# Cross attention inside a decoder layer: value matmuls in four 32-column strips over pairs of row tiles

## The chip, the cores and the metric

The kernel runs on one core of a Trainium2 chip. The metric is the time of one execution on the device, in microseconds (us). A core has engines that each work through a queue of their own in order: TensorE (PE in the rows, with its weight loads as PEld), VectorE (DVE), ScalarE (ACT), GpSimd (POOL) and SyncE (SP, which here only starts transfers). They wait for each other through semaphores. An instruction that waits holds up everything behind it in its queue.

## The reference

One decoder layer on `x` of 4 batches, 2048 rows, 512 columns: causal self-attention with a linear bias, then cross attention over 154 context rows with 16 heads of 32 columns, then a mixture of 8 small experts; after each a residual addition and a layer normalisation. The part that the change touches is this:

```python
x = _layernorm(x + self_attention(x))
...
v = (ctx @ Wv.T).reshape(N, -1, H, D)      # H = 16 heads, D = 32
k = (ctx @ Wk.T).reshape(N, -1, H, D)
q = (x @ Wq.T).reshape(N, Sq, H, D)
scores = jnp.einsum('nqhd,nkhd->nhqk', q, k)
scores = jnp.where(mask == 0, NEG, scores)
attn = softmax(scores / sqrt(D), axis=-1)
out = jnp.einsum('nhqk,nkhd->nqhd', attn, v).reshape(N, Sq, E)
x = _layernorm(x + out @ Wo.T)
x = _layernorm(x + experts(x))
```

All of it is float32. Dense products are made of three matmuls on operands split into a high and a low part (`product`, lines 56 to 58).

## The kernel before

`attention_part` computes the self-attention and the keys and values of the context. `post_part` does the rest, and all of the change but the layout of the values lies there.

`post_part` goes through 16 groups of four row tiles (128 rows each). It is a software pipeline of four stages: Q (transposing `x`, query products), A (scores to the output projection of the cross attention), M (value and gate products of the experts) and F (top-2 weights, second expert product, result). In one pass of the main loop (kind QAMF, 13 passes) PE works on stage A of one group, on M of the group before it, on F of the one before that and on Q of the next. Kinds Q, QAW, QAM ahead of the loop and AMF, MF, F behind it are the same list with stages left out.

The order of the work is the text `SCHEDULE`. Each word is a step such as `scores.4`, `pT.3.1` or `v.2`; each engine goes through the whole list and issues its own share of each step in that order. So where a word stands sets its place in all queues at once. I call the words of one line of `SCHEDULE` a slot, by the number of its `scores`.

The steps that matter here, with what each engine does:

- `scores.n`: PE makes the scores of eight heads (eight matmuls of 32 rows each, four at a time on four row strips of the array). DVE adds the mask, takes the maximum per head and keeps the result in `probs` (I call this mask n), then makes `shift`. PE's next `scores` waits for that.
- `exps.n`: ACT does eight exponentials of 154 columns, then copies the last 26 columns of each head to `probs_end`.
- `pT.n.0`, `pT.n.1`, `pT.n.2`: PE turns the probabilities (4, 4 and 2 turns of 128x128), ACT copies them out to `pT`.
- `pv.n`: PE multiplies the turned probabilities of each head (stationary, 128 columns) with that head's values (33 columns moving: 32 values and a column of ones that gives the sum of the row), then twice with 132 columns for the last 26 context rows. DVE takes the reciprocal of the sums and scales (`head_outputs`).
- `oT.t`, `wo.t`, `x2.t`: PE turns the output of tile t, ACT and DVE split it into high and low part; PE multiplies with `wo`; DVE adds the residual (`add_attention`) and, when POOL has the inverse deviation, normalises (`finish_x2`).
- `x1T`, `x2T`, `vT`, `hT`: PE turns a tile, ACT takes the high part (line 1072), DVE the low part (line 1146); `xq`, `v`, `gate`, `w2` are the products that read them.

Turns use two PSUM banks in turn (`trp`), products two others (`mmp`): a turn or product waits until the one two places before it has been read out. An ACT copy frees the bank of a `pT`, the DVE low part frees that of the others.

```python
SPLIT = ("x1T", "oT", "x2T", "vT", "hT")
PRODUCTS = ("xq", "pv", "wo", "v", "gate", "w2")
...
def tr_bank(*key):
    k, n = bank_use("tr", kind, i, *key)
    pe.wait_ge(tr_free[k], n)
    return trp[k]
```

Of the kernel before, what the change touches and what calls it, by code (L numbers as in the profile page):

```python
# [38 lines left out]
VB = DH + 1  # L39
# [65 lines left out]
def attention_part(nc, xT, rest, ident, ready, ctx, x_rows, xT_tiles, wqk_d, wvT_d, slope_d, x1_d):  # L105
# [73 lines left out]
    with ExitStack() as scope:  # L179
# [12 lines left out]
        with ExitStack() as early:  # L192
# [7 lines left out]
            ctx_vm = early_sb("vm_all", [P, B, HEADS * VB])  # L200
            ctx_vr = early_sb("vr_all", [P, B, 4, 4 * VB])
# [111 lines left out]
        def _(pool):  # L313


            pool.memset(ctx_vm[:], 1.0).then_inc(c_preset, 1)
            pool.memset(ctx_vr[:], 0.0).then_inc(c_preset, 1)
            pool.wait_ge(c_preset, 2)
            for j in range(4):
                pool.memset(ctx_vr[32 * j:32 * j + CREM, :, :, j * VB + DH:(j + 1) * VB], 1.0).then_inc(c_preset, 1)  # L320
            pool.wait_ge(c_preset, 6)
# [193 lines left out]
        def _(dve):  # L515
# [8 lines left out]
            dve.wait_ge(c_preset, 6)  # L524
            for b in range(B):
                dve.wait_ge(c_v_full, b + 1)

                for half in range(2):
                    dve.tensor_copy(
                        ctx_vm[:, b, half * HALF * VB:(half + 1) * HALF * VB].rearrange(  # L530
                            "p (r c v) -> p r c v", r=4, c=2)[:, :, :, 0:DH],
                        bank[b][:, half * 256:(half + 1) * 256].rearrange("p (c r d) -> p r c d", c=2, r=4))
                for j in range(4):
                    h0 = 4 * (j % 2) + j // 2
                    src = bank[4 + b][0:CREM, :].rearrange("p (a x) -> p a x", a=2)
# [76 lines left out]
def post_part(nc, ident, ready, wg_d, x1_d, kT_d, vm_d, vr_d, mask_d, bv_d, bg_d, alpha_d, gain_d, shift_d, out_d):  # L612
# [22 lines left out]
        scores.0 xq.2 x2T.0 exps.0 xq.3 ranks v.0 gate_exp x2T.1 split.0  # L635
        scores.1 pT.0.0 pT.0.1 v.1  pT.0.2 exps.1 vT.0 pv.0
        scores.2 weigh pT.1.0 pT.1.1 gate.0 pT.1.2 exps.2 vT.1 pv.1 hT.0 split.1
        scores.3 pT.2.0 pT.2.1 w2.0 pT.2.2 oT.0 skip.0 exps.3 gate.1 hT.1 y.0 x2T.2 pv.2 wo.0
        scores.4 pT.3.0 pT.3.1 w2.1 pT.3.2 hT.2 skip.1 exps.4 x2.0 v.2 y.1 x2T.3 pv.3 vT.2 split.2
        scores.5 pT.4.0 pT.4.1 w2.2 pT.4.2 oT.1 skip.2 exps.5 gate.2 hT.3 y.2 pv.4 wo.1  # L640
        scores.6 pT.5.0 pT.5.1 v.3  pT.5.2 x1T.0 exps.6 x2.1 pv.5 x1T.1 vT.3 split.3
        scores.7 pT.6.0 pT.6.1 w2.3 pT.6.2 oT.2 skip.3 exps.7 y.3 pv.6 x1T.2 wo.2
        pT.7.0 pT.7.1 gate.3 pT.7.2 x1T.3 tanh x2.2 pv.7
        xq.0 oT.3 xq.1 moments wo.3 x2.3
# [4 lines left out]
            x2T.0 ranks v.0 gate_exp x2T.1 weigh vT.0 v.1 x2T.2 hT.0 gate.0 hT.1 vT.1 v.2 x2T.3  # L649
# [7 lines left out]
        "A": "xq.2 xq.3 scores exps pT pv oT wo x2",  # L657
        "M": "x2T v skip vT gate tanh moments",
# [16 lines left out]
    def position(ring, kind, i, key, per=1):  # L675
# [9 lines left out]
        return i * (count // per) + fixed if KINDS[kind] > 1 else fixed  # L685

# [8 lines left out]
    with ExitStack() as scope:  # L695
# [15 lines left out]
        vm = sb("vm", [P, HEADS * VB])  # L711
        vr = sb("vr", [P, 4 * 4 * VB])
# [32 lines left out]
        inv_sum = sb("inv_sum", [P, HALF])  # L745
# [45 lines left out]
        exp_done = sem("exp_done")  # L791
        mo_a_ready = sem("mo_a_ready")
# [17 lines left out]
        chain_a_sem = sem("chain_a")  # L810
# [26 lines left out]
        def _(sp):  # L837
# [46 lines left out]
        def _(pool):  # L884
# [12 lines left out]
            def body(kind, q, a, m, f, i):  # L897
                for what, *at in PLANS[kind]:
# [39 lines left out]
        def _(pe):  # L938
            pe.wait_ge(constants, 8)

            def body(kind, q, a, m, f, i):
# [31 lines left out]
                for what, *numbers in PLANS[kind]:  # L973
# [14 lines left out]
                    elif what == "scores":  # L988
                        t, half = divmod(at, 2)
                        if at == 0:  # L990
                            pe.wait_ge(keys_in, 32 * (a + 1))
                        if at < 2:
                            pe.wait_ge(q_out, a * C + 2 * at + 2)
# [20 lines left out]
                    elif what == "pv":  # L1014
# [4 lines left out]
                        tr_out("pT", at, 0)  # L1019
# [108 lines left out]
        def _(dve):  # L1128
# [9 lines left out]
            def body(kind, q, a, m, f, i):  # L1138
# [258 lines left out]
```

## Time and profile before

| what | us |
|---|---|
| three runs | 2976.65, 2974.6, 2970.28 |
| median | 2974.6 |
| span of the profiled execution, first to last instruction | 2967.1 |
| its own time is not among the runs; from the median to the span | 7.5 |
| PE busy | 2778.9 |
| DVE busy | 1563.2 |
| ACT busy | 1110.8 |
| POOL busy | 488.5 |

The self-attention fills the time up to about 1306 us, `post_part` the rest. One pass of the main loop takes 98.99 us; PE is busy for 93.08 us of it. The granted clock of PE is a share of its full speed: 1.00 stands for 2.4 GHz, 0.50 for 1.2 GHz. PE's busy time counts overlapping matmuls once, but an end is modelled, so I read PE's costs from the distance of one start to the next.

### The profile page before, as it was taken

What the parts mean: (1) busy time and instruction counts of PE and PEld (TensorE: products, weight loads), DVE (VectorE), ACT (ScalarE), POOL (GpSimd) and SP (SyncE); (2) the same over time, 40 slices, a digit from 0 to 9 for tenths busy, and PEclk for the clock granted to TensorE, in tenths of its full rate; (3) what the DMA queues carried; (4) which work ended last, traced back from release to release, by engine and by line L of the source; (5) the groups of instructions that cost most, each with busy time, mean ns of one, the idle gap of its engine ahead of it and who ended that gap; (6) DMA issues with size and microseconds to landing.
All of it is one profiled execution on the core that took longest, in us unless ns stands there. A gap on an engine that the chain in (4) does not pass through costs nothing.

```text
span 2967.1 us, 50087 instructions
## 1 busy us (share of the span) xinstructions
PE 2778.9 (94%) x16768; PEld 2327.6 (78%) x16768; DVE 1563.2 (53%) x5057; ACT 1110.8 (37%) x2527; POOL 488.5 (16%) x753
## 2 busy tenths in 40 slices
PE   7999999999999999969999999999999999999995
PEld 4878888888788878857887887788778877887874
DVE  2433343334333433325566676667666766676665
ACT  1322232223222222126554454445444544454541
POOL 2110011001110111000121221122112211221123
PEclk9999999999999999988999999999999999999997
DMA  4210121001100210030111101110111011101100
GB/s 145 68 36 24 34 69 40 29 33 58 50 26 25 72 40 29 22 129 15 42 40 45 55 26 41 45 55 24 43 45 55 23 43 45 54 24 43 31 22 29
DMA packets 58626, 131.64 MB, mean 44 GB/s; under 512 B 7377, under 2 KB 10065, under 8 KB 58450
## 3 DMA queue, kind: packets, MB, share of 16 engines
q1 hardware_dynamic: 42114, 75.81, 8.2%
q0 software_dynamic: 16336, 53.77, 5.2%
q8 instruction: 75, 1.23, 0.2%
q14 instruction: 101, 0.83, 0.1%
HBM read 92.58 MB, written 36.98 MB: 44 GB/s over the span
## 4 chain that ended last, share of the span: by engine, by line
PE 38%; DVE 7%; ACT 5%; issue 4%; POOL 1%; DMA 0%; DVEq 0%; SPq 0%; ACTq 0%; POOLq 0%
PE p_mmp L56 8%; PE p_mmp L57 8%; PE p_mmp L58 8%; PE p_mmp L1024 5%; PE p_trp L1012 4%; PE p_trp L960 3%; ACT post_probs L1095 3%; DVE post_probs L1164 2%; PE p_mmp L1030 1%; PE p_scores L1000 1%; DVE post_hid L1261 1%; DVE post_x2T_lo L1146 1%; ACT post_vT_hi L1072 1%; DVE post_vT_lo L1146 1%; DVE post_x1T_lo L1146 0%
## 5 line engine op out<-in xcount | busy, mean ns | idle before, releaser
L1088 ACT ACTIVATE post_pT<-p_trp 128x512 f32<-128x512 f32 (+1 forms) x384 | 196.2, 526 | 468.9 <-PE p_trp L1012 464.0
L1095 ACT ACTIVATE post_probs<-post_probs,post_shift 128x154 f32<-128x154 f32 x1024 | 334.3, 412 | 52.6 <-DVE post_shift L1168 52.5
L502 ACT ACTIVATE attn_pT_hi<-a_trp 128x512 fp32r<-128x512 f32 (+3 forms) x160 | 85.0, 532 | 555.2 <-PE a_trp L432 555.0
L1164 DVE CUSTOM_DVE_ANT_0 post_probs<-p_scores,post_mask_row 128x154 f32<-128x154 f32 x1024 | 253.0, 313 | 55.4 <-issue 42.5
L1024 PE MATMUL p_mmp<-post_vm,post_pT 128*128 128x33 f32 x2048 | 243.2, 274 | 0.5 <-ACT post_pT L1088 0.3
L1024 PEld LDWEIGHTS p_mmp<-post_vm,post_pT 128*128 128x128 f32 x2048 | 242.3, 194 | 1.3 <-issue 1.3
L56 PE MATMUL scores<-attn_xT_hi,attn_qT_lo 128*128 128x512 f32 (+3 forms) x640 | 231.7, 362 | 7.8 <-issue 5.0
L58 PE MATMUL scores<-attn_xT_hi,attn_qT_hi 128*128 128x512 f32 (+3 forms) x640 | 232.7, 364 | 0.0
L57 PE MATMUL scores<-attn_xT_lo,attn_qT_hi 128*128 128x512 f32 (+3 forms) x640 | 232.4, 363 | 0.0
L56 PE MATMUL a_mmp<-attn_v_hi,attn_pT_lo 128*128 128x512 f32 x544 | 222.6, 409 | 1.8 <-DVE attn_pT_lo L575 1.8
L583 DVE CUSTOM_DVE_ANT_0 attn_probs<-scores,attn_alibi 128x512 f32<-128x512 f32 (+3 forms) x160 | 97.9, 612 | 229.2 <-PE scores L58 223.8
L58 PE MATMUL a_mmp<-attn_v_hi,attn_pT_hi 128*128 128x512 f32 x544 | 213.3, 392 | 0.0
L57 PE MATMUL a_mmp<-attn_v_lo,attn_pT_hi 128*128 128x512 f32 x544 | 212.2, 390 | 0.0
L1012 PE MATMUL p_trp<-ident,post_probs 128*128 128x128 f32 x1024 | 157.2, 286 | 36.5 <-DVE post_vT_lo L1146 14.0
L915 POOL TENSOR_TENSOR post_norm<-post_norm,post_plus_half 128x8 f32<-128x8 f32 x64 | 106.4, 1663 | 456.3 <-DVE post_norm L1202 456.3
L1012 PEld LDWEIGHTS p_trp<-ident,post_probs 128*128 128x128 f32 x1024 | 112.2, 144 | 76.5 <-DVE post_vT_lo L1146 20.7
L575 DVE TENSOR_TENSOR attn_pT_lo<-a_trp,attn_pT_hi 128x512 fp32r<-128x512 f32 (+3 forms) x160 | 97.1, 607 | 127.6 <-ACT attn_pT_hi L502 127.2
L56 PEld LDWEIGHTS scores<-attn_xT_hi,attn_qT_lo 128*128 128x128 f32 x640 | 121.2, 189 | 28.3 <-issue 8.9
L56 PE MATMUL p_mmp<-post_wv_hi,post_x2T_lo 128*128 128x512 f32 x256 | 108.2, 423 | 37.1 <-DVE post_x2T_lo L1146 37.1
L57 PEld LDWEIGHTS scores<-attn_xT_lo,attn_qT_hi 128*128 128x128 f32 x640 | 121.4, 190 | 19.3
L58 PEld LDWEIGHTS scores<-attn_xT_hi,attn_qT_hi 128*128 128x128 f32 x640 | 121.5, 190 | 17.5
L563 DVE TENSOR_TENSOR attn_v_lo<-a_mmp,attn_v_hi 128x512 fp32r<-128x512 f32 x64 | 44.3, 692 | 158.7 <-ACT attn_v_hi L485 158.7
(210 smaller groups left out, 6447.5 us busy)
## 6 DMA issues: line engine op xcount, KB each, us to landing
attn_x_in<-xT_tiles_in SPq DMA_DIRECT2D x64, 256.0 KB, 2.7
attn_res<-x_rows_in POOLq DMA_DIRECT2D x64, 256.0 KB, 2.9
x<-attn_res POOLq DMA_DIRECT2D x64, 256.0 KB, 2.3
post_x<-x SPq DMA_DIRECT2D x16, 1024.0 KB, 6.8
post_x_res<-x SPq DMA_DIRECT2D x64, 256.0 KB, 3.3
result<-post_y POOLq DMA_DIRECT2D x64, 256.0 KB, 2.4
post_kT<-ctx_kT SPq DMA_DIRECT2D x16, 308.0 KB, 3.6
post_vm<-ctx_vm SPq DMA_DIRECT2D x16, 264.0 KB, 2.7
```

Source lines behind the costliest of these rows:

```text
L56: pe.matmul(out, ll, rh, start=start, stop=False, skip_group_check=skip)
L57: pe.matmul(out, lh, rl, start=False, stop=False, skip_group_check=skip)
L58: return pe.matmul(out, lh, rh, start=False, stop=stop, skip_group_check=skip)
L575: dve.tensor_tensor(pT_lo[:, 0:w], trp[k][:, 0:w], pT_hi[:, 0:w].bitcast(F32), ALU.subtract).then_inc(tr_free[k], 1)
L583: dve.tensor_tensor_reduce(probs[i % 2][:, k * 512:k * 512 + w], scores[k][:, 0:w], bias[:, at:at + w], 1.0, CUT, ALU.add, ALU.max, chunk_ ...
L915: pool.tensor_tensor(norm[:, t, :], norm2[:, t, :], plus_half[:], ALU.pow).then_inc(norm_ready, 1)
L960: last = pe.transpose(out[:, c * P:(c + 1) * P], src[:, c * P:(c + 1) * P], ident[:])
L1012: last = pe.transpose(out[:, j * P:(j + 1) * P], src[:, col:col + P], ident[:])
L1024: pe.matmul(out[:, j * VB:(j + 1) * VB], turned[:, j, :], vm[:, h * VB:(h + 1) * VB], start=(j == 0), stop=False, skip_group_check=True)
L1088: act.activation(pT[at % 2][:, first:first + heads, :], trp[k][:, 0:heads * P].rearrange("p (c n) -> p c n", c=heads), ACT.Copy) \
L1095: act.activation(head, head, ACT.Exp, bias=shift[:, at % 2, j:j + 1], scale=float(DH) ** -0.5).then_inc(exp_done, 1)
L1164: dve.tensor_tensor_reduce(probs[n % 2][:, j * CTX:(j + 1) * CTX], scores[:, j // 2, at:at + CTX], mask_row[:], 1.0, CUT, ALU.add, ALU.max ...
```

## The change

The values become the stationary operand: each head's 128x32 block is loaded into one of four column strips of the array, and the turned probabilities of two row tiles (256 columns) stream through it. A pair of tiles and half the heads make one `pv.p`, so there are four instead of eight in a pass. The output comes out already turned (values by rows), so `oT` no longer turns anything. The sums of the rows can no longer ride as a 33rd column: ACT accumulates them in each exponential (`accum_out`), and a new step `inv.p` brings the reciprocals to the output's shape: DVE takes the reciprocals and spreads them over 32 columns each, PE turns that, ACT copies it to `o`. Then DVE multiplies, ACT takes the high part from `o`, DVE the low part. The scores of two tiles alternate between half the heads (`half_of`, `tile_of`). `wo.2`, `wo.3`, `x2.2` and `x2.3` of a group move to the next pass, and `SCHEDULE` is written anew. `beats` shares the memory of `gate`, the context values lose their column of ones, and `dynamic_dma_scratch_size` is set.

```diff
     SCHEDULE = """
-        scores.0 xq.2 x2T.0 exps.0 xq.3 ranks v.0 gate_exp x2T.1 split.0
-        scores.1 pT.0.0 pT.0.1 v.1  pT.0.2 exps.1 vT.0 pv.0
...
+        scores.0 xq.2 wo.2 exps.0 ranks x2.2 xq.3 gate_exp wo.3 x2T.0 split.0
+        scores.1 pT.0.0 pT.0.1 x2.3 v.0 pT.0.2 exps.1 x2T.1 weigh vT.0 v.1
+        scores.2 pT.1.0 pT.1.1 gate.0 pT.1.2 exps.2 inv.0 hT.0 pv.0 vT.1 w2.0 oT.0 skip.0 split.1
...
-    TRANSPOSES = ("x1T", "pT", "oT", "x2T", "vT", "hT")
+    TRANSPOSES = ("x1T", "pT", "inv", "x2T", "vT", "hT")
...
 # TensorE
-                        for j in range(HALF):
-                            h = half * HALF + j
-                            pe.matmul(out[:, j * VB:(j + 1) * VB], turned[:, j, :], vm[:, h * VB:(h + 1) * VB],
-                                      start=(j == 0), stop=False, skip_group_check=True)
-                        tr_out("pT", at, 2)
-                        for four in range(2):
...
+                        for c2 in range(2):
+                            for r in range(4):
+                                h = half * HALF + 4 * c2 + r
+                                pe.matmul(out[r * DH:(r + 1) * DH, c2 * PAIR:(c2 + 1) * PAIR],
+                                          vm[:, h * DH:(h + 1) * DH], pT[half][:, 4 * c2 + r, :],
+                                          start=(c2 == 0), stop=False, skip_group_check=True)
+                        for c2 in range(2):
+                            last = pe.matmul(out[:, c2 * PAIR:(c2 + 1) * PAIR], vr[:, 2 * half + c2, :],
+                                             pT[half][:, HALF + c2, :], start=False, stop=True, skip_group_check=True)
...
-                    elif what == "oT":
-                        product_out(pe, kind, i, "pv", 2 * at)
-                        product_out(pe, kind, i, "pv", 2 * at + 1)
-                        turn(o[:], C, what, at)
+                    elif what == "inv":
+                        pe.wait_ge(inv_ready, a * (NH // 2) + at + 1)
+                        out = tr_bank(what, at)
+                        for c2 in range(2):
+                            for tt in range(2):
+                                last = pe.transpose(out[:, c2 * PAIR + tt * P:c2 * PAIR + (tt + 1) * P],
+                                                    o[:, tt, c2 * P:(c2 + 1) * P], ident[:])
...
 # ScalarE
                             act.activation(head, head, ACT.Exp, bias=shift[:, at % 2, j:j + 1],
-                                           scale=float(DH) ** -0.5).then_inc(exp_done, 1)
+                                           scale=float(DH) ** -0.5,
+                                           accum_out=row_sum[:, at % 4, j:j + 1]).then_inc(exp_done, 1)
...
+                    elif what == "inv":
...
+                        act.activation(o[:].rearrange("p c n -> p (c n)"), trp[k][:], ACT.Copy).then_inc(tr_free[k], 1)
                     elif what == "oT":
-                        high(oT[0][:], C, what, at)
...
+                        act.activation(oT[0][:, at % 2 * 2:at % 2 * 2 + 2, :], o[:], ACT.Copy).then_inc(tr_hi, 1)
...
 # VectorE
-                def head_outputs(n):
...
+                def inverse_sums(p):
+                    dve.wait_ge(exp_done, a * (EXPS * NH) + EXPS * (2 * p + 2))
+                    at = 2 * p % 4
+                    dve.reciprocal(inv_sum[:], row_sum[:, at:at + 2, :]).then_inc(inv_done, 1)
+                    dve.wait_ge(inv_done, a * (NH // 2) + p + 1)
+                    dve.tensor_copy(o[:].rearrange("p t (h d) -> p t h d", d=DH),
+                                    inv_sum[:].unsqueeze(3).broadcast_to([P, 2, HALF, DH])).then_inc(inv_ready, 1)
+
+                def head_outputs(p):
...
+                    dve.tensor_tensor(both_chunks, bank[:], both_chunks, ALU.mult).then_inc(mm_free[k], 1)
+                    product_out(dve, kind, i, "pv", p)
+                    dve.sem_inc(o_ready, 1)
+                    high_taken(dve, kind, i, "oT", p)
+                    chunks = slice(p % 2 * 2, p % 2 * 2 + 2)
+                    dve.tensor_tensor(oT[1][:, chunks, :], o[:], oT[0][:, chunks, :].bitcast(F32), ALU.subtract) \
+                       .then_inc(oT_ready, 1)
...
-    nc = bacc.Bacc("TRN2", target_bir_lowering=False, num_devices=1)
+    nc = bacc.Bacc("TRN2", target_bir_lowering=False, num_devices=1, dynamic_dma_scratch_size=8192)
```

ScalarE's queue in slots 0 and 1 of a pass of the main loop, before: the high part of `x2T.1` is taken, later the copy of `pT.0.2`, the exponentials of `exps.1`, the high part of `vT.0`.

```order
L1072 ACTIVATE post_x2T_hi<-p_trp1 128x512
...
L1088 ACTIVATE post_pT0<-p_trp0 128x256
L1092 REGISTER_ALU
L1095 ACTIVATE post_probs1<-post_probs1,post_shift 128x154 x8
L1097 REGISTER_ALU
L1098 ACTIVATE post_probs_end1<-post_probs1 128x8x26
L1071 REGISTER_ALU
L1072 ACTIVATE post_vT_hi<-p_trp1 128x512
```

The same place of the changed kernel:

```order
L1090 ACTIVATE post_pT0<-p_trp1 128x2x128
L1094 REGISTER_ALU
L1097 ACTIVATE post_probs1,post_row_sum<-post_probs1,post_shift 128x154 x8
L1100 REGISTER_ALU
L1101 ACTIVATE post_probs_end1<-post_probs1 128x8x26
L1073 REGISTER_ALU
L1074 ACTIVATE post_x2T_hi<-p_trp0 128x512
L1073 REGISTER_ALU
L1074 ACTIVATE post_vT_hi<-p_trp1 128x512
```

The high part of `x2T.1` has moved from a slot ahead of `exps.1` to right behind it; the product `v.1`, which reads it, now ends that same slot.

TensorE's queue in slot 4 of the changed kernel (`ident,post_o` is the turn of `inv.1`, `post_vm` and `post_vr` are `pv.1`):

```order
L997 MATMUL p_scores<-post_kT,post_qT 128x154 x8
L1004 REGISTER_ALU
L1009 MATMUL p_trp0<-ident,post_probs1 128x128 x4
L1009 MATMUL p_trp1<-ident,post_probs1 128x128 x4
L941 REGISTER_ALU
L1034 MATMUL p_trp0<-ident,post_o 128x128 x4
L1009 MATMUL p_trp1<-ident,post_probs_end1 128x128 x2
...
L957 MATMUL p_trp0<-ident,post_val 128x128 x4
L1022 MATMUL p_mmp0<-post_pT1,post_vm 32x256 x8
L1026 MATMUL p_mmp0<-post_pT1,post_vr 128x256 x2
```

VectorE's queue in the same slot of the changed kernel, from the last of the eight masked heads of `scores.4` on:

```order
L1176 ISA post_row_max 128x1
L1179 REGISTER_ALU
L1180 TENSOR_SCALAR post_shift<-post_row_max 128x8
...
L1186 RECIPROCAL post_inv_sum<-post_row_sum 128x16
...
L1188 COPY post_o<-post_inv_sum 128x512
```

The turn of `inv.1` stands third behind `scores.4` on TensorE; the spread reciprocals that it turns stand behind the whole mask of `scores.4` on VectorE. Neither was there before.

ScalarE's queue in slot 7 of the changed kernel:

```order
L1074 ACTIVATE post_x1T_hi<-p_trp0 128x4x128
L1094 REGISTER_ALU
L1097 ACTIVATE post_probs1,post_row_sum<-post_probs1,post_shift 128x154 x8
L1100 REGISTER_ALU
L1101 ACTIVATE post_probs_end1<-post_probs1 128x8x26
L1073 REGISTER_ALU
L1074 ACTIVATE post_x1T_hi<-p_trp1 128x4x128
```

The exponentials of `exps.7` stand between the high parts of `x1T.2` and `x1T.3`; the query product `xq.0`, which needs both, is TensorE's next step in that slot. Before, `xq.0` came a slot later.

## Rows read from the trace of the kernel before

**Rows 1.** Page, part 1: engine, busy us, share of the span, instructions.

```profile
PE 2778.9 (94%) x16768; PEld 2327.6 (78%) x16768; DVE 1563.2 (53%) x5057; ACT 1110.8 (37%) x2527; POOL 488.5 (16%) x753
```

**Rows 2.** Stretches: length, busy PE, PEld, DVE, ACT, POOL, PE clock, DMA share.

```profile
61.50:65.00 3.50, 3.50 (x11) 2.68 (x10) 0.00 (x0) 0.00 (x0) 0.45 (x1) 0.52 1.01 316
...
1410.58:1498.31 87.73, 83.84 (x626) 71.67 (x625) 48.42 (x208) 47.40 (x117) 16.24 (x17) 1.00 0.12 36
...
1992.10:2091.09 98.99, 93.08 (x674) 79.54 (x673) 67.12 (x246) 49.42 (x122) 21.56 (x29) 1.00 0.13 42
```

**Rows 3.** Waits of PE in that pass: us in total, times, longest.

```profile
PE p_mmp L56 <- DVE post_x2T_lo L1146: 2.8, 1, 2.8
PE p_trp L1012 <- DVE post_x1T_lo L1146: 1.0, 1, 1.0
PE p_trp L1012 <- DVE post_vT_lo L1146: 0.9, 2, 0.6
```

**Rows 4.** Timeline of PE in slot 1 of that pass: start, us, what.

```profile
2005.33 0.81 PE L1000 MATMUL p_scores<-post_kT,post_qT 32*128 32x154 f32 x16
2006.07 1.40 PE L1012 MATMUL p_trp<-ident,post_probs 128*128 128x128 f32 x8
2007.22 0.48 PE L56 MATMUL p_mmp<-post_wv_hi,post_x2T_lo 128*128 128x512 f32 x1
...
2009.88 0.40 PE L58 MATMUL p_mmp<-post_wv_hi,post_x2T_hi 128*128 128x512 f32 x1
2010.11 0.38 PE L1012 MATMUL p_trp<-ident,post_probs_end 128*128 128x128 f32 x2
2010.33 0.60 PE L960 MATMUL p_trp<-ident,post_val 128*128 128x128 f32 x4
2010.77 1.87 PE L1024 MATMUL p_mmp<-post_vm,post_pT 128*128 128x33 f32 x16
2012.47 0.70 PE L1030 MATMUL p_mmp<-post_vr,post_pT 128*128 128x132 f32 x4
2013.10 0.81 PE L1000 MATMUL p_scores<-post_kT,post_qT 32*128 32x154 f32 x16
```

**Rows 5.** Timeline of PE at the start of the kernel: wide float32 matmuls.

```profile
31.79 3.62 PE L390 MATMUL a_trp<-ctx_wv,ctx_ctx 128*26 128x512 f32 x8
35.34 3.70 PE L390 MATMUL scores<-ctx_wv,ctx_ctx 128*128 128x512 f32 x8
```

**Rows 6.** Timeline of ACT in slot 1 of the pass.

```profile
2010.53 0.38 ACT L1088 ACTIVATE post_pT<-p_trp 128x256 f32<-128x256 f32 x1 [2.43 <-PE p_trp L1012]
2010.81 2.61 ACT L1095 ACTIVATE post_probs<-post_probs,post_shift 128x154 f32<-128x154 f32 x8
2013.45 0.38 ACT L1098 ACTIVATE post_probs_end<-post_probs 128x208 f32<-128x208 f32 x1
2013.73 0.58 ACT L1072 ACTIVATE post_vT_hi<-p_trp 128x512 fp32r<-128x512 f32 x1
```

**Rows 7.** Timeline of ACT in the self-attention: an exponential's accumulated sum.

```profile
74.26 0.19 ACT L508 ACTIVATION_READ_ACCUMULATOR attn_probs<-attn_probs,attn_neg_max 128x1 f32 x1
74.35 1.13 ACT L479 ACTIVATE attn_xT_hi<-attn_x_in 128x512 fp32r<-128x512 f32 x2
```

**Rows 8.** Timeline of DVE in slot 1 of the pass: mask, shift, a low part.

```profile
2006.67 0.31 DVE L1164 CUSTOM_DVE_ANT_0 post_probs<-p_scores,post_mask_row 128x154 f32<-128x154 f32 x1
...
2008.69 0.17 DVE L1168 TENSOR_SCALAR post_shift<-post_row_max 128x8 f32<-128x8 f32 x1
...
2014.35 0.69 DVE L1146 TENSOR_TENSOR post_vT_lo<-p_trp,post_vT_hi 128x512 fp32r<-128x512 f32 x1 [3.34 <-ACT post_vT_hi L1072]
```

**Rows 9.** Timeline of DVE: a 512-column pass from SBUF to SBUF, a reciprocal.

```profile
2054.54 0.54 DVE L1156 TENSOR_SCALAR post_y<-post_y,post_mo_y,post_rstd_y 128x512 f32<-128x512 f32 x1
2055.00 0.20 DVE L1174 RECIPROCAL post_inv_sum<-p_mmp 128x8 f32<-128x8 f32 x1
```

**Rows 10.** Timeline of DVE: a residual addition with its moments, then the next mask.

```profile
2035.20 0.69 DVE L1186 TENSOR_TENSOR post_x<-p_mmp,post_x_res 128x512 f32<-128x512 f32 x1 [1.81 <-PE p_mmp L58]
...
2037.03 0.32 DVE L1164 CUSTOM_DVE_ANT_0 post_probs<-p_scores,post_mask_row 128x154 f32<-128x154 f32 x1
```

More of the change, by code:

```diff
@@ L634, in post_part @@
     SCHEDULE = """
-        scores.0 xq.2 x2T.0 exps.0 xq.3 ranks v.0 gate_exp x2T.1 split.0
-        scores.1 pT.0.0 pT.0.1 v.1  pT.0.2 exps.1 vT.0 pv.0
[L637 to L644, printed above, removed]
+        scores.0 xq.2 wo.2 exps.0 ranks x2.2 xq.3 gate_exp wo.3 x2T.0 split.0
+        scores.1 pT.0.0 pT.0.1 x2.3 v.0 pT.0.2 exps.1 x2T.1 weigh vT.0 v.1
+        scores.2 pT.1.0 pT.1.1 gate.0 pT.1.2 exps.2 inv.0 hT.0 pv.0 vT.1 w2.0 oT.0 skip.0 split.1
+        scores.3 pT.2.0 pT.2.1 gate.1 pT.2.2 x2T.2 exps.3 y.0 hT.1 v.2 w2.1 skip.1 x2T.3
+        scores.4 pT.3.0 pT.3.1 inv.1 pT.3.2 exps.4 y.1 vT.2 pv.1 hT.2 w2.2 oT.1 skip.2 v.3 split.2
+        scores.5 pT.4.0 pT.4.1 wo.0 pT.4.2 exps.5 y.2 hT.3 gate.2 x2.0 wo.1
+        scores.6 pT.5.0 pT.5.1 inv.2 pT.5.2 vT.3 exps.6 x2.1 pv.2 w2.3 oT.2 skip.3 x1T.0 x1T.1 split.3
+        scores.7 pT.6.0 pT.6.1 gate.3 pT.6.2 x1T.2 exps.7 y.3 x1T.3 tanh xq.0
+        pT.7.0 pT.7.1 inv.3 pT.7.2 xq.1 moments pv.3 oT.3
     """
@@ L656, in post_part @@
         "Q": "x1T xq.0 xq.1",
-        "A": "xq.2 xq.3 scores exps pT pv oT wo x2",
-        "M": "x2T v skip vT gate tanh moments",
+        "A": "xq.2 xq.3 scores exps pT inv pv oT wo.0 wo.1 x2.0 x2.1",
+        "M": "wo.2 wo.3 x2.2 x2.3 x2T v skip vT gate tanh moments",
         "F": "ranks gate_exp weigh hT w2 y",
@@ L720, in post_part @@
         probs_end = [sb(f"probs_end{i}", [P, HALF * 32]) for i in range(2)]
-        pT = [sb(f"pT{i}", [P, HALF + 2, P]) for i in range(2)]
-        o = sb("o", [P, D])
-        oT = split("oT", [P, C, P])
+        pT = [sb(f"pT{i}", [P, HALF + 2, PAIR]) for i in range(2)]
+        o = sb("o", [P, 2, PAIR])
+        oT = split("oT", [P, C, PAIR])
         x2 = sb("x2", [P, T, D])
@@ L1027, in body @@
-                        for four in range(2):
-                            w = 4 * VB
-                            at_v = (2 * half + four) * w
-                            last = pe.matmul(out[:, four * w:(four + 1) * w], turned[:, HALF + four, :],
-                                             vr[:, at_v:at_v + w], start=False, stop=True, skip_group_check=True)
-                        last.then_inc(mm_full, 1)
-                    elif what == "oT":
-                        product_out(pe, kind, i, "pv", 2 * at)
-                        product_out(pe, kind, i, "pv", 2 * at + 1)
-                        turn(o[:], C, what, at)
+                        newest = dict(bank_use("tr", kind, i, "pT", 2 * at + 1, k) for k in range(3))
@@ new lines, in head_outputs @@
+                def head_outputs(p):
+                    k, bank = mm_ready("pv", p)
+                    if p == 3:
+                        dve.sem_inc(values_free, 1)
+                    turned, n = bank_use("tr", kind, i, "inv", p)
+                    dve.wait_ge(tr_free[turned], n + 1)
+                    both_chunks = o[:].rearrange("p c n -> p (c n)")
+                    dve.tensor_tensor(both_chunks, bank[:], both_chunks, ALU.mult).then_inc(mm_free[k], 1)
[5 more added lines that the diff above has]
+                       .then_inc(oT_ready, 1)
@@ L1287, in body @@
                             whole[at].take_low(dve, c)
-                    elif what == "pv":
+                    elif what == "inv":
+                        inverse_sums(at)
+                    elif what == "oT":
                         head_outputs(at)
-                    elif what == "oT":
-                        low(oT[1][:], oT[0][:], C, what, at)
                     elif what == "wo":
```

131 lines of the change are left out of this document (64 added, 67 removed).

## The prediction

> **What bounds the kernel now.** I read the page first: PE is busy for 94% of the span, the other engines for half of it or less [rows 1]. Then one pass of the main loop by stretches: 98.99 us, PE busy for 93.08, DVE for 67.12, ACT for 49.42, PE's clock at 1.00 [rows 2]. Then what PE waits for in that pass: 2.8, 1.0 and 0.9 us head a list of five that adds up to 5.8 [rows 3]. So PE's own work bounds the pass at about 93.2 us, and DVE and ACT run ahead of it by little: every wait in the list ends with a low part on DVE that stood behind exponentials or a mask. The timeline shows how such a wait is made. ACT begins `exps.1` when it has copied `pT.0.2`, is done with it 2.92 us later and only then takes the high part of `vT.0` (2010.81 to 2013.73) [rows 6]; DVE, idle for 3.34 us, adds the low part until 2015.04 [rows 8]. `vT.0` had been turned at 2010.33 [rows 4]. This costs little now because PE has `pv.0` and `scores.2` to do first. The rest of this text asks whether the new order still has such work at each place.
>
> **The strips.** `pv` costs 2010.77 to 2013.10, 2.33 us [rows 4], eight times in a pass: 18.6. Afterwards four times 8 strip matmuls and 2 full ones, each of 256 columns and, as in all float32 rows, recorded as two instructions. Eight records of 512 columns take 3.55 us with 26 stationary columns (31.79 to 35.34) [rows 5]: 0.44 each, 0.22 for 256 columns. One after the other a `pv` would be 20 times 0.22, 4.4 us. Side by side the 16 strip records are four rounds, 0.9 us, and with the full ones 1.8. No row shows column strips. The nearest are the row strips of `scores`: 16 records of 154 columns would be 2.1 us one by one (0.44 x 154/512 x 16) and take 0.74 (2005.33 to 2006.07) [rows 4], so four do run at once. I take 1.9 with a little for the change of shape, and keep 4.4 for the range. PE's own work becomes 93.2 - 18.6 + 7.6 = 82.2 us a pass. The turns of `inv` replace those of `oT`, 16 each.
>
> **The other engines.** An accumulated sum puts 0.09 us between an exponential and the next ACT instruction (74.26 to 74.35) [rows 7]: eight times 0.09 makes `exps` 3.66 instead of 2.92 us, 6 us a pass. ACT also copies `inv` (0.6, four times); the high parts of `oT` stay. DVE gains four spreads of about 0.54 with a reciprocal of 0.20 [rows 9] and the four products with 512 columns instead of eight with half that; it loses four reciprocals: about 1 us a pass. Neither engine becomes the bound by its sum. What remains is the order.
>
> **The order, walked through.** I followed the five queues through one pass, starting each step when its engine is free and its inputs are there. Prices: scores 0.74, turn of four 0.44 (out about 0.64 after its start), product 2.89, `pT.n.2` 0.22 [rows 4]; mask until `shift` 2.19, low part 0.69 [rows 8]; high part 0.58 [rows 6]; residual addition with moments 1.7, within the 1.83 that the next mask lets it have [rows 10]; 0.05 for a semaphore. PE then waits at these places, where the old order had none:
>
> - `v.1` needs the low part of `x2T.1`, whose high part now stands behind `exps.1` on ACT. From the start of `pT.0.2` on: 0.42 until ACT copies, 0.28, 3.66 exponentials, 0.58 high, 0.69 low, 0.1: 5.7 us. PE has two turns and that `pT` to do, 1.1, and waits 0.2 for `v.0`. Wait **4.4**.
> - `xq.0` needs the low part of `x1T.3`, behind `exps.7`: 0.5 + 3.66 + 0.58 + 0.69 + 0.1 = 5.5 after `x1T.2`'s high part began; PE has 0.2 to do. Wait **5.3**.
> - `inv.0`, `inv.1`, `inv.2`: DVE spreads the reciprocals only behind the mask of the scores that PE has just made: 2.1 + 0.2 + 0.54, and in slot 2 `gate.0` (0.9) between. PE is there after two turns, 0.88 (slot 2: 3.0). DVE starts the mask late by what it still owes: 1.0 us behind the scores of slot 2, 1.3 of slot 4 (low part of `x2T.3`), 2.4 of slot 6 (addition of `wo.1`). Waits 1.8, 2.4 and 4.5: **8.7**. The next turn but one needs the bank of `inv` and waits for ACT's copy, and `w2.0` for `hT.0` behind it: **2.0**.
> - `gate.1` and `v.3` need the banks of `pv.0` and `pv.1`, which DVE frees behind the addition of a `w2` (1.7 + 0.69 after its result); `w2.2` needs `hT.2`, whose high part stands behind `exps.4` and `vT.2`. Waits 1.0, 2.6 and 3.0: **6.6**.
> - `pT.6.0` needs the bank of `x1T.0`, and that low part stands behind `w2.3`'s addition and all of `oT.2` (0.69, ACT 0.6, 0.69): **3.1**.
> - `v.2` behind a low part after mask and `gate.1` 2.1; `pT.0.1` and `pT.3.1` 1.0 each; two small ones 0.6: **4.7**.
>
> Sum 34.8, so a pass takes 82.2 + 34.8 = 117.0 us, **18.0 more** than 98.99. The saving of 11 us is in it. I count 1 us for the clock: PE's first wait at the start of the self-attention was followed by a stretch at 0.52 of full speed, nearly the lower of the two levels (61.5 to 65.0) [rows 2], in which 3.5 us of work cost up to 1.7 more; the 2.8 us wait of the main loop was followed by none. The Trainium skill ("TensorE: Matmul & The Clock Gate", section on HAM oscillation) says that long PE idle gaps between bursts bring the clock down each time. By that rule all three waits above 4 us would cost 1.7 each, 5 us a pass, and the time would be 52 us above my sum; no wait as long as these recurs in the main loop now.
>
> **Outside the loop.** QAM (87.73 us [rows 2]) has the same waits without those of stage F and gets `wo.2` and `wo.3`: +10. AMF has all but the two at `x1T` and `xq.0`: 18.0 - 8.4, +10. QAW +2 (longer exponentials on its chain, shorter `pv`), MF and F +4 for two products that end later. Together +26. The self-attention is untouched; ahead of it some fills and copies go or change, under 1 us. The smaller DMA scratch is not seen in any row; POOL, busy 488 us of the span, has time, and I count nothing.
>
> **Sum.** 13 x (18.0 + 1.0) + 26 = 273; 2967 + 273 = 3240, and with the 7.5 us between span and median 3248.
>
> **Rivals.** (1) *The strips do not overlap.* Then `pv` costs 2.5 us more; behind `pv.0` and `pv.1` most of it falls into waits that are there anyway (1.9 and 0.8 stay), behind the other two none: 7.7 a pass, 13 passes and two more: 3360. For it: no row shows column strips; against: the row strips. (2) *Faster: PE stays the bound.* The waits add up only to what they do now, 5.8: a pass of 88.0, 13 times 11 us less and some 15 in the passes around the loop: 2975 - 158 = 2817. It holds if DVE and ACT get to the low parts before PE does; the change is faster as long as the waits stay under 98.99 - 82.2 = 16.8 us a pass. For it: their busy sums leave 15 us and more free in 82. Against: the two waits behind `exps.1` and `exps.7` and the three at `inv` alone are 18.4, and each follows from one queue's order, not from a sum. The Trainium skill ("TensorEngine Tiling", Performance Considerations) offers up to four times the speed for this swap of operands with column tiling; that is this rival's first half, and the same section warns that PSUM evacuation does not speed up with it. (3) *The waits are shorter than I walked*, because DVE and ACT catch up where I let them be late: half of the 34.8 leaves 99.6 a pass and 2990 or so; three quarters 108.3, and with 20 outside the loop 3115.
>
> **Chances and range.** My walk with strips side by side (3150 to 3330) 0.70; rival 1 0.12; slower, but by less (up to 3150) 0.08; within 0.2%, about what a measurement of this kernel tells from no change, 0.02; faster 0.08. The range leaves out the faster cases, the equal one and the tail above rival 1: 3110 to 3370.
>
> **What would show it.** In a profile of the changed kernel: a pass of about 117 us, PE busy for some 80; among PE's waits `x2T`'s low part ahead of `v.1` and `x1T`'s ahead of `xq.0` at 4 to 5 us each and `o` from DVE at three places; the strip line with starts of four at a time, `pv` about 1.9. It would be wrong if PE reached `v.1` within 2 us of the turn of `vT.0`, or if the strips came one by one.

## The result and the profile after

The changed kernel takes 3486.69 us (median of four runs, 3481.37 to 3487.75), the kernel before 2973.97 (four runs, 2970.28 to 2976.65): a ratio of 1.172, 95% interval 1.170 to 1.174. It is slower by some 513 us where the prediction said 273, and lies above its range. The profiled execution has a span of 3479.6 us, 512.5 more than before.

The page, part 1, answers to [rows 1]:

```profile
PE 2855.1 (82%) x15488; PEld 2239.7 (64%) x15488; DVE 1557.2 (45%) x4973; ACT 1237.3 (36%) x3615; POOL 492.1 (14%) x748
```

PE has 1280 instructions fewer, as the strips promised, and is busy for *longer* than before. Why, stands in the clock. The 13 passes of the main loop as one stretch each, first of the kernel before, then of the changed one (length, busy us and instructions of PE, PEld, DVE, ACT, POOL, granted clock of PE, DMA share, GB/s):

```profile
1498.31:2784.10 1285.79, 1211.44 (x8738) 1035.27 (x8737) 872.42 (x3198) 642.56 (x1586) 280.30 (x377) 1.00 0.13 42
```

```profile
1520.31:3270.14 1749.83, 1301.51 (x7697) 983.27 (x7697) 868.93 (x3146) 744.78 (x2470) 285.71 (x377) 0.87 0.10 31
```

A pass takes 134.6 instead of 98.9 us: 464.0 of the 512.5 us are made in the loop, 48.5 in the passes around it. One pass of the changed kernel, whole and in some of its slots (0 to 4, 6, and 7 with 8):

```profile
2058.44:2192.97 134.53, 99.94 (x594) 75.65 (x593) 66.80 (x242) 57.30 (x190) 21.98 (x29) 0.86 0.10 31
2058.44:2072.00 13.56, 12.79 (x70) 9.94 (x69) 7.38 (x31) 5.69 (x21) 0.74 (x2) 1.00 0.43 137
2072.00:2090.71 18.71, 11.97 (x59) 9.12 (x58) 11.33 (x36) 6.77 (x23) 0.74 (x2) 0.82 0.05 14
2090.71:2102.53 11.82, 9.83 (x80) 7.33 (x79) 5.64 (x25) 6.56 (x23) 1.64 (x1) 1.00 0.00 0
2102.53:2117.32 14.79, 10.86 (x72) 8.51 (x71) 8.88 (x30) 6.72 (x23) 4.25 (x5) 1.00 0.05 18
2117.32:2139.84 22.52, 15.19 (x80) 9.99 (x79) 9.85 (x31) 7.89 (x25) 4.54 (x7) 0.79 0.03 12
...
2149.89:2164.96 15.07, 10.38 (x73) 7.26 (x72) 7.61 (x31) 6.18 (x22) 2.63 (x3) 0.77 0.07 19
2164.96:2192.97 28.01, 18.88 (x106) 15.04 (x105) 10.88 (x39) 11.99 (x32) 5.89 (x6) 0.76 0.08 23
```

Slots 0 and 2 run at 1.00, and so does slot 3 with its waits of 1.5 and 2.3 us. The slots with the longer waits ahead of `v.1`, `v.3`, `inv.2`, `pT.6.0` and `xq.0` stand at 0.76 to 0.82, a mixture of 1.00 and 0.50. What PE waited for in the pass (in total, times, longest), to be held against [rows 3]; line 1034 is the turn of an `inv`, 1009 that of probabilities, 957 another turn, 56 the first matmul of a product:

```profile
PE p_trp L1034 <- DVE post_o L1188: 8.1, 3, 4.4
PE p_mmp L56 <- DVE post_x2T_lo L1158: 6.4, 2, 4.1
PE p_mmp L56 <- issue: 4.9, 1, 4.9
PE p_mmp L56 <- DVE post_o L1198: 4.1, 2, 2.7
PE p_trp L1009 <- DVE post_x1T_lo L1158: 3.6, 1, 3.6
PE p_trp L1009 <- DVE post_x2T_lo L1158: 3.4, 2, 2.5
PE p_mmp L56 <- DVE post_hT_lo L1158: 1.5, 2, 1.2
PE p_mmp L56 <- DVE post_x L1212: 0.8, 1, 0.8
PE p_trp L957 <- ACT post_o L1109: 0.7, 2, 0.5
PE p_trp L1034 <- ACT post_pT L1090: 0.6, 1, 0.6
```

They add up to 34.1 us; before it was 5.8. The wait put down to "issue" is that of `xq.0`: DVE's low part of `x1T.3` ran until 2180.85, and `xq.0` began at 2180.95. The first of the long ones, slot 1, on the timeline:

```profile
2081.35 0.41 ACT L1097 ACTIVATE post_probs<-post_probs,post_shift 128x154 f32<-128x154 f32 x1
2081.60 0.66 PE L957 MATMUL p_trp<-ident,post_val 128*128 128x128 f32 x4
...
2085.02 0.58 ACT L1074 ACTIVATE post_x2T_hi<-p_trp 128x512 fp32r<-128x512 f32 x1
2085.63 0.69 DVE L1158 TENSOR_TENSOR post_x2T_lo<-p_trp,post_x2T_hi 128x512 fp32r<-128x512 f32 x1 [4.09 <-ACT post_x2T_hi L1074]
2086.38 0.80 PE L56 MATMUL p_mmp<-post_wv_hi,post_x2T_lo 128*128 128x512 f32 x1 [4.12 <-DVE post_x2T_lo L1158]
2086.97 0.63 PE L57 MATMUL p_mmp<-post_wv_lo,post_x2T_hi 128*128 128x512 f32 x1
2087.40 0.63 PE L58 MATMUL p_mmp<-post_wv_hi,post_x2T_hi 128*128 128x512 f32 x1
...
2089.69 0.39 PE L58 MATMUL p_mmp<-post_wv_hi,post_x2T_hi 128*128 128x512 f32 x1
2089.92 0.40 PE L56 MATMUL p_mmp<-post_wv_hi,post_x2T_lo 128*128 128x512 f32 x1
```

This is the chain that the prediction walked: the high part of `x2T.1` only after the 3.67 us of `exps.1`, then the low part, then `v.1`. New is what stands behind the wait: the first matmuls of `v.1` begin 0.43 us apart (2086.97 to 2087.40), the last ones 0.23 (2089.69 to 2089.92). That is the step between the two levels of the clock.

The strips in the changed kernel (`pv.3`, then the next pass):

```profile
2190.91 1.07 PE L1022 MATMUL p_mmp<-post_pT,post_vm 128*32 128x256 f32 x16
2191.91 1.13 PE L1026 MATMUL p_mmp<-post_pT,post_vr 128*128 128x256 f32 x4
2192.97 0.81 PE L997 MATMUL p_scores<-post_kT,post_qT 32*128 32x154 f32 x16
```

Sixteen strip records take 1.0 us from start to next start (2190.91 to 2191.91), about as long as the four full ones behind them (1.06): they run four at a time. A `pv` costs 2.06 us (1.9 forecast; 2.33 before, twice as often [rows 4]).

### The profile page after: what moved, and what is told of

Same layout as the page of the kernel before. It is cut to its first block, busy times and chain, and to the rows that moved or that the text cites. A ratio compares the mean times of both kernels' runs of the same rounds, so it can differ in the third digit from the quotient of the medians.

```text
span 3479.6 us, 48479 instructions
## 1 busy us (share of the span) xinstructions
PE 2855.1 (82%) x15488; PEld 2239.7 (64%) x15488; DVE 1557.2 (45%) x4973; ACT 1237.3 (36%) x3615; POOL 492.1 (14%) x748
## 4 chain that ended last, share of the span: by engine, by line
PE 31%; DVE 15%; issue 8%; ACT 8%; DVEq 0%; DMA 0%; POOL 0%; SPq 0%; ACTq 0%; POOLq 0%
PE p_mmp L56 7%; PE p_mmp L57 7%; PE p_mmp L58 7%; ACT post_probs L1097 4%; DVE post_probs L1176 3%; PE p_trp L1009 3%; PE p_mmp L1022 2%; PE p_mmp L1026 2%; PE p_trp L957 2%; DVE post_stats L1300 1%; DVE post_y L1298 1%; DVE post_o L1198 1%; PE p_trp L1034 1%; DVE post_stats L1214 1%; DVE post_x L1212 1%
## 5 line engine op out<-in xcount | busy, mean ns | idle before, releaser
L1097 ACT ACTIVATE post_probs<-post_probs,post_shift 128x154 f32<-128x154 f32 x1024 | 417.5, 412 | 66.1 <-DVE post_shift L1180 65.9
L1009 PE MATMUL p_trp<-ident,post_probs 128*128 128x128 f32 x1024 | 165.6, 306 | 106.3 <-DVE post_x1T_lo L1158 49.6
L56 PE MATMUL p_mmp<-post_wv_hi,post_x2T_lo 128*128 128x512 f32 x256 | 140.3, 548 | 134.1 <-DVE post_x2T_lo L1158 96.8
L1009 PEld LDWEIGHTS p_trp<-ident,post_probs 128*128 128x128 f32 x1024 | 127.4, 156 | 136.9 <-issue 69.5
L1097 ACT ACTIVATION_READ_ACCUMULATOR post_probs<-post_probs,post_shift 128x1 f32 x1024 | 194.0, 189 | 0.0
L56 PE MATMUL p_mmp<-post_x1T_hi,post_wq_lo 128*128 128x512 f32 x256 | 119.9, 468 | 76.4 <-issue 75.0
L56 PEld LDWEIGHTS p_mmp<-post_wv_hi,post_x2T_lo 128*128 128x128 f32 x256 | 66.5, 260 | 161.3 <-DVE post_x2T_lo L1158 70.7
L1034 PE MATMUL p_trp<-ident,post_o 128*128 128x128 f32 x256 | 49.9, 327 | 128.6 <-DVE post_o L1188 122.4
```

The source lines that it names most:

```text
L56: pe.matmul(out, ll, rh, start=start, stop=False, skip_group_check=skip)
L1009: last = pe.transpose(out[:, j * P:(j + 1) * P], src[:, col:col + P], ident[:])
L1034: last = pe.transpose(out[:, c2 * PAIR + tt * P:c2 * PAIR + (tt + 1) * P], o[:, tt, c2 * P:(c2 + 1) * P], ident[:])
L1097: act.activation(head, head, ACT.Exp, bias=shift[:, at % 2, j:j + 1], scale=float(DH) ** -0.5, accum_out=row_sum[:, at % 4, j:j + 1]).then ...
```

## The experiments

Eight kernels. Ratios are to the kernel before: 2971.94 us (nine runs) for the waits filled with turns, the one wait, the kernel without accumulated sums and the first of the two new orders, 2974.05 (nine runs) for the other four.

### Useless work in the waits

```diff
+    FILL = {("pT", 0, 1): (6, ("v", 0)), ("v", 1): (36, ("v", 1)), ("inv", 0): (12, ("inv", 0)),
...
+                    if kind == "QAMF" and (what, *numbers) in FILL:
+                        n, key = FILL[what, *numbers]
+                        spare = (tr_bank if key[0] in TRANSPOSES else mm_bank)(*key)
+                        for j in range(n):
+                            pe.transpose(spare[:, j % 4 * P:(j % 4 + 1) * P], ident[:], ident[:])
```

> The changed kernel with useless turns on TensorE put into the twelve longest waits of a pass of the main loop (239 turns of 0.109 us, 26 us of the 34; they write a bank that the next product or turn overwrites). If the clock is what my sum lacks, it stays up because TensorE is not idle, the pass falls from 134.6 to 117 to 120 us although work is added, and the whole is 3260 to 3300 us. If the products are slow for another reason, or TensorE's own work was mis-sized, the pass stays at 134 or grows, and the whole is 3480 us or more.

Measured: 3375.53 us (3371.24 to 3378.63), a ratio of 1.135 [1.133, 1.137]. 111 us less than the changed kernel with 239 more instructions of PE in each pass; the clock of the loop rose from 0.87 to 0.97 and the pass fell to 126.3, less far than forecast. Two of the causes were mine: the turns ahead of `gate.1` waited 2.57 us for a bank that ACT had not read out, and PE, with 239 more instructions in its loop, began each pass 2.0 us late (with the 105 more of the next kernel it did not); a stretch at lower clock followed both. (VectorE starts a pass late as well, as the other orders below show.) So once more, with fewer and longer instructions:

```diff
+                            pe.matmul(spare[:], wv[0][:, 0, 0:P], wo[0][:, 0, :], start=True, stop=True,
+                                      skip_group_check=True)
```

> The changed kernel again with useless work in the waits, but better placed: 105 products of 512 columns (0.234 us each, 24.6 us) in place of 239 turns, none ahead of gate.1 (where the turns themselves had waited 2.6 us for a bank) and fewer ahead of pT.6.0. If the clock is all that my sum lacks, a pass falls to 119 to 122 us (the walk at full clock with 4.7 us for VectorE's start of a pass gives 119.3) with a granted clock of 0.98 or more, the whole 3280 to 3330. If something else is missing too, the pass stays at the 126.3 of the turns or above, the whole 3370 us or more.

Measured: 3337.67 us (3331.05 to 3341.75), 1.123 [1.120, 1.125], 149 us less than the changed kernel, 8 us above the forecast of the clock's theory and 32 under that of the other. One pass of it, with the columns as above:

```profile
2383.91:2507.34 123.43, 111.39 (x699) 84.67 (x698) 66.46 (x242) 57.13 (x190) 22.04 (x29) 1.00 0.11 33
```

The clock is 1.00 throughout. The fillers alone are busy for 26.8 us of this pass, which leaves 84.6 of the 111.4 for TensorE's own work in this order at full clock; in the changed kernel it was 99.9. With the 12.0 that stay idle, fillers and waits take 38.8 us where the walk had 34.8 for the waits; with 2.4 more of TensorE's own work that makes the pass some 6 us longer than the 117 of the walk.

### One wait put into the kernel before

```diff
-        scores.0 xq.2 x2T.0 exps.0 xq.3 ranks v.0 gate_exp x2T.1 split.0
-        scores.1 pT.0.0 pT.0.1 v.1  pT.0.2 exps.1 vT.0 pv.0
+        scores.0 xq.2 x2T.0 exps.0 xq.3 ranks v.0 gate_exp split.0
+        scores.1 pT.0.0 pT.0.1 pT.0.2 exps.1 x2T.1 vT.0 v.1 pv.0
```

> The kernel before with two words moved: x2T.1 behind exps.1 and v.1 behind vT.0, as the changed order has them. By the queues TensorE then waits 3.8 us ahead of v.1 in each pass that has stages A and M. If a wait costs its own length, a pass is 102.8 us and the whole 3025 us or less, since other waits may shrink. If the half clock follows it as in the changed kernel, there are 1.7 to 3.4 us on top: a pass of 104.5 to 106.2, the whole 3050 to 3080 us. If there is work to hide it, 2975.

Measured: 3059.97 us (3058.99 to 3067.06), 1.030 [1.028, 1.031]. The wait came out at 3.83 us. One pass, its slots 0, 1 and 2 and the rest:

```profile
2666.30:2680.51 14.21, 11.43 (x58) 8.64 (x57) 8.08 (x33) 4.91 (x13) 0.74 (x2) 0.88 0.45 150
2680.51:2695.46 14.95, 10.81 (x68) 8.66 (x67) 4.83 (x21) 5.44 (x14) 0.00 (x0) 0.77 0.00 0
2695.46:2702.71 7.25, 7.00 (x66) 6.46 (x65) 6.58 (x28) 4.42 (x13) 0.00 (x0) 1.00 0.00 0
2702.71:2772.20 69.49, 67.64 (x486) 58.43 (x486) 47.91 (x165) 34.33 (x83) 20.81 (x27) 1.00 0.09 29
sum 105.90, PE 96.88 PEld 82.19 DVE 67.40 ACT 49.08 POOL 21.56; mean PE 24.22 PEld 20.55 DVE 16.85 ACT 12.27 POOL 5.39
```

The pass is 6.9 us longer than 98.99: 3.8 us are PE's own work at the lower clock (96.88 against 93.08 [rows 2]), 3.1 more waiting. So a wait of this length costs nearly twice itself, in a kernel that has no strips. Of this, 1.0 us arises ahead of the new wait, in slot 0 (14.21 us, before 13.23, though the turn of `x2T.1` has left it), behind the wait for `v.0` that was there before.

### Two words moved in the changed kernel

```diff
-        scores.1 pT.0.0 pT.0.1 x2.3 v.0 pT.0.2 exps.1 x2T.1 weigh vT.0 v.1
+        scores.1 pT.0.0 pT.0.1 x2.3 v.0 pT.0.2 x2T.1 exps.1 weigh vT.0 v.1
...
-        scores.7 pT.6.0 pT.6.1 gate.3 pT.6.2 x1T.2 exps.7 y.3 x1T.3 tanh xq.0
+        scores.7 pT.6.0 pT.6.1 gate.3 pT.6.2 x1T.2 x1T.3 exps.7 y.3 tanh xq.0
```

> The changed kernel with two words of SCHEDULE moved: x2T.1 ahead of exps.1 and x1T.3 ahead of exps.7. In the walk the waits ahead of v.1 and xq.0 shrink from 4.4 to 0.9 and from 5.1 to 1.6, one of 1.0 appears at inv.3, and a pass is 6.2 us shorter. If the waits cost their own length, 3487 less 85 is 3400 us. If the half clock behind the two goes with them (about 1.7 and 3.4 us a pass), a pass is 11.3 shorter and the whole 3320 to 3350. If the waits come back at the next step, 3487.

Measured: 3326.74 us (3323.0 to 3338.69), 1.120 [1.118, 1.123], 160 us less. The loop:

```profile
1505.31:3118.32 1613.01, 1246.44 (x7698) 942.12 (x7697) 867.50 (x3146) 745.58 (x2470) 285.72 (x377) 0.91 0.11 33
```

A pass is 10.5 us shorter: 6.3 of waiting ((1749.83 - 1301.51 - 1613.01 + 1246.44)/13) and 4.2 of PE's work ((1301.51 - 1246.44)/13), where the walk had 6.2 for the waits.

### No accumulated sums

```diff
                             act.activation(head, head, ACT.Exp, bias=shift[:, at % 2, j:j + 1],
-                                           scale=float(DH) ** -0.5,
-                                           accum_out=row_sum[:, at % 4, j:j + 1]).then_inc(exp_done, 1)
+                                           scale=float(DH) ** -0.5).then_inc(exp_done, 1)
```

> The changed kernel without the accumulated sums: ScalarE's exponentials leave accum_out out, and the sums of the rows are set once to the constant 32, so the softmax is not normalised by its own sums. exps is 0.74 us shorter. In the walk the waits of v.1, xq.0, inv.2 and w2.2 shrink by 0.7 each, waits 30.4 instead of 34.4, a pass 4.2 us shorter: 3487 less 60 is 3425 us. If the shorter waits give some of the clock back, it is less: down to 3380. If the accumulators are off the path, 3487.

Measured: 3411.09 us (3407.29 to 3418.56), 1.147 [1.146, 1.149]: 76 us less, between the two forecasts. Waits behind exponentials were shorter as walked (`v.1` 3.4 instead of 4.1, `inv.2` 3.7 instead of 4.4), and the clock of the loop went from 0.87 to 0.88. The accumulators account for 76 of the 513 us in this order. That they cost it only because `exps` stands in the chain of the waits fits the orders below, which keep them.

### Another order for the same work

```diff
-        scores.1 pT.0.0 pT.0.1 x2.3 v.0 pT.0.2 exps.1 x2T.1 weigh vT.0 v.1
+        scores.1 x2T.0 gate_exp x1T.0 wo.2 exps.1 pT.0.0 weigh pT.0.1 v.0 pT.0.2 pT.1.0 pT.1.1
...
-        scores.7 pT.6.0 pT.6.1 gate.3 pT.6.2 x1T.2 exps.7 y.3 x1T.3 tanh xq.0
+        scores.7 hT.3 exps.6 wo.1 gate.2 x1T.3 vT.3 exps.7 w2.3 pT.6.0 pT.6.1 gate.3 xq.0 inv.2 y.2 y.3 skip.2 ...
```

> The changed kernel with another order in SCHEDULE and nothing else: strips, accumulated sums and the turned reciprocals stay. The order is made so that each low part is there before TensorE comes to it; walked through with the same prices, TensorE waits 1 to 4 us in a pass instead of 34. If the order alone makes the waits and the waits alone bring the clock down, a pass is 83 to 86 us with the granted clock at 1.00, the loop 1080 to 1120, and the whole 2780 to 2830 us, faster than before. If the strips, the accumulators or the memory that they touch slow TensorE by themselves, the pass stays near its busy time of 100 us in any order, and the whole is 3000 us or more.

Measured: 2822.26 us (2819.41 to 2823.3), 0.950 [0.948, 0.951]: faster than the kernel before, with the strips, the accumulators and the turned reciprocals all in. A pass took 89.6 instead of 83 to 86. Most of the rest is seen in DVE's timeline at the start of a pass (its scores had begun at 1925.40):

```profile
1927.16 0.69 DVE L1202 TENSOR_TENSOR post_oT_lo<-post_o,post_oT_hi 128x512 fp32r<-128x512 f32 x1 [0.76 <-ACT post_oT_hi L1114]
1932.82 0.32 DVE L1175 CUSTOM_DVE_ANT_0 post_probs<-p_scores,post_mask_row 128x154 f32<-128x154 f32 x1 [4.97 <-issue]
```

PE waited 3.1 us for that mask at `scores.1`, and the slot behind it stood at 0.86. A second order took 4.7 us of this kind into the walk (it moves other steps too, so it does not test the mask alone):

```diff
-        scores.0 xq.2 ranks exps.0 xq.3 split.0
-        scores.1 x2T.0 gate_exp x1T.0 wo.2 exps.1 pT.0.0 weigh pT.0.1 v.0 pT.0.2 pT.1.0 pT.1.1
+        scores.0 x2T.0 exps.0 ranks xq.2 gate_exp split.0
+        scores.1 v.0 weigh pT.0.0 pT.0.1 wo.2 pT.0.2 x2T.1 xq.3 hT.0
...
```

> As the first mended order, another order in SCHEDULE and nothing else. In the first one VectorE started the first mask of a pass 5 us after it had ended the pass before, without a wait that the trace shows, and TensorE waited 3.1 us at the second scores. This order was walked with 4.7 us of that kind at the start of each pass, and gives TensorE products to do there. If the stall belongs to the start of a pass and can be hidden, a pass is 84 to 86 us instead of 89.8 and the whole 2750 to 2790. If it moves with the order or costs TensorE all the same, 2810 to 2840.

Measured: 2790.42 us (2786.47 to 2792.01), 0.938 [0.937, 0.940]: at the upper end of the forecast, the best of all, 6.2% under the kernel before. Its loop:

```profile
1503.12:2618.46 1115.34, 1081.92 (x7697) 860.00 (x7697) 848.51 (x3146) 745.41 (x2470) 291.09 (x377) 1.00 0.15 48
```

A pass of 85.8 us at full clock, PE busy for 83.2 of it with the same 7697 instructions that took 1301.51 us in the changed kernel.

### The strips in pairs

```diff
-                        for c2 in range(2):
-                            for r in range(4):
+                        for r in range(4):
+                            for c2 in range(2):
```

> The first mended order (2822 us), with the two loops around the strip matmuls swapped: the two matmuls of one strip come one behind the other instead of four different strips in turn. If strips overlap only with their neighbours in the queue, the eight matmuls are ten rounds of 0.216 us instead of four: 2.16 instead of 0.86 us, 5.2 us more in a pass, 70 to 80 us more in all. If TensorE overlaps them in any order, 2822.

Measured: 2826.46 us (2821.98 to 2831.08), 0.950 [0.949, 0.952], the same as the first mended order. The sixteen records still take 1.09 us:

```profile
2242.27 1.09 PE L1021 MATMUL p_mmp<-post_pT,post_vm 128*32 128x256 f32 x16
```

How the loops are nested does not matter to the overlap. Strips that cannot overlap at all were not tried.

## Why the prediction was wrong

The direction and the mechanism were right; one term of the sum was mis-sized. **"I count 1 us for the clock"** is the step that failed: the lower clock costs some 14 us a pass, and some 3 us more of longer work on PE were in no term.

- *PE's own work, forecast 82.2 us a pass.* At full clock it is 83.2 (second mended order). The strips run four at a time; rival 1 is out. In the changed kernel the same instructions are busy for 100.1 us a pass (1301.51/13), 16.9 more; the sign "PE busy for some 80" failed. Not all of it is the clock's. By the clock record of the trace PE is at the lower level for 34.4 us of a pass and busy in 29.9 of them; with matmuls 0.43 instead of 0.23 us apart, a little under half of that, some 14 us, is lost to the clock. The waits filled with products give 13 to 15 (99.9 less the 84.6 above, or less 86.8 where fillers and own work overlap and count as own). The other 3 us or so go with the waits in another way. Ends are a likely part: a product's last matmul is recorded for 0.39 us where the next would begin after 0.23, and PE's busy time lies in some 22 pieces a pass, in the second mended order in 7. I estimate 2.3 us from these numbers; it was not tested.
- *The waits, forecast 34.8 us a pass.* Measured 34.5 (1749.83 less 1301.51, by 13). Rivals 2 and 3 are out: DVE and ACT did not catch up. The larger places of the walk:

| place | forecast | measured |
|---|---|---|
| `v.1` | 4.4 | 4.1 |
| `xq.0` | 5.3 | 4.9 |
| `inv.0`, `inv.1`, `inv.2` | 8.7 | 8.1 |
| `gate.1`, `v.3`, `w2.2` | 6.6 | 5.3 |
| `pT.6.0` | 3.1 | 3.6 |
| `v.2` | 2.1 | 2.3 |
| `pT.0.1` | 1.0 | 2.5 |

  The last row is off by DVE's late start of a pass, which the walk did not have. That the sum comes within 0.3 us is in part luck: `w2.2`, forecast at 3.0, waited 1.2, and that makes up for the last row.
- *The accumulators.* 3.67 us for each `exps` in the trace, 3.66 forecast.
- *The clock.* I had a price for it, 1.7 us behind a wait, and charged next to nothing, because the 2.8 us wait of the loop before [rows 3] was followed by no fall. That holds for the pass that I read; in one other of the 12 passes with this wait the clock did fall (matmuls at 1604.77 and 1605.20, a pass of 100.7 us). The 117.7 us of work and waits (83.2 + 34.5) are what the walk gave; the 16.9 of longer work make them the 134.6. That the clock is the cause and not an accompaniment is shown from both sides: with PE kept at useless work it stays at 1.00 and the pass falls to 123.4 though work is added; with one wait put into the old kernel it falls there too, and costs as much again as the wait. The Trainium skill ("TensorE: Matmul & The Clock Gate", section on HAM oscillation) says that long idle gaps between bursts bring the clock down each time; the runs agree, but the 5 us a pass that I drew from it for the three waits above 4 us were about a third of the price. The Trainium skill (the same title, section on a second HAM failure mode) also says that frequent short idling does it; slot 4, at 0.79 with waits of 0.9, 2.2, 0.5, 1.2 and 2.7 us, agrees.
- *Outside the loop, forecast 26 us.* Measured 48.5: QAW 4.5, QAM 17.5, the three kinds behind the loop 26.5, at clocks of 0.80, 0.90 and 0.84 (before: 0.84, 1.00 and 0.87). In QAM and behind the loop the same term is missing: QAM has PE busy for 82.91 us, hardly less than the 83.84 before [rows 2], though the strips take work away. QAW was at a lower clock before as well.

Together: 13 x 15.9 (16.9 less the 1.0 that I had) is 207, of which some 170 are the clock's, the passes around the loop 22, and the rest of 10 us is the 1.0 more of PE's own work in each pass less 0.3 of waits.

So a pass is 35.7 us longer in three parts, by the loop's rows of before and after: 10.0 us less of PE's own work (1211.44/13 is 93.2, now 83.2), 28.8 more of waiting (34.5 against 5.7) and 16.9 of the same work taking longer, most of it by the clock. The last two belong to the order, not to the strips: the second mended order has the first part and neither of the others, and is 13.1 us a pass under the kernel before.

What stays open is when exactly a wait brings the clock down. The wait of some 2.8 us ahead of `v.0` stood in 12 of the 13 passes of the kernel before, and the clock fell behind one of them. In the kernel with one wait more it stood at the same place (2.6 to 3.1 us, once 3.8) and the clock fell behind 10 of 12, with matmuls 0.43 us apart in the pass shown; its passes vary from 100.9 to 108.6 us. So the wait's length alone does not decide it; no run here tells what does.

## What to carry to other kernels

A wait of TensorE, where it bounds the kernel, has to be charged twice: its own length, and what the work behind it loses if the clock falls. Here 34.5 us of waiting a pass brought some 14 us of loss to the clock with it, about two fifths as much again. Before a rewritten order is judged, walk each operand of each product back through the queues that make it: behind eight exponentials on ScalarE or a mask on VectorE, operands here came 1.5 to 4.9 us late, and moving two words gave back 160 us. Where the waits stayed, work thrown away in them still shortened the pass here, from 134.6 to 123.4 us.

## What the runs showed of the hardware

- In the loop of the changed kernel the clock fell behind every wait of 2.7 to 4.9 us (five places, 13 passes each), behind the 2.3 us ahead of `v.2` in 5 passes of 13, and directly behind none of the waits of 1.4 and 1.5 us ahead of `gate.1` and `inv.0`. Work took nearly twice as long behind a fall (0.43 us between matmuls instead of 0.23).
- VectorE begins a pass of the main loop late, without a wait that the trace shows. What stood ahead of its mask in the changed kernel, by the releaser (us in total, times):

```profile
  issue: 47.1, 12
```

  That is 3.9 us, 12 times for 13 passes, so once for each return to the start of the loop. In the kernel before it was 42.5 us, 12 times, and the 2.8 us wait ahead of `v.0` came 12 times as well. The Trainium skill ("Runtime: NRT & Kernel Launch", section on instruction fetch mechanics) says that a branch to code that the engine doesn't hold makes it wait for a fetch; the count agrees with that, and that it is a fetch was not shown. In the second mended order VectorE is idle there for about as long (4.13 us in one pass), but until TensorE's scores come, so that TensorE does not wait for it.
- Column strips of one float32 product overlap four at a time in either order of issue: 16 records in 1.07 and 1.09 us.
